# Maxima over the keys of a streamed cross attention: transposes on TensorE replaced by a GpSimd partition all-reduce

**Trace summary.** The page is one execution under the profiler, slowest core; times in us unless marked ns, Lnnn a source line. Parts: engine busy times, 40 slices in busy tenths (PEclk is TensorE's granted clock), DMA queues, the critical chain, the costliest instruction groups (busy, mean ns, idle before and its releaser), DMA issues. The chain is left out here.

```text
span 1546.6 us, 19705 instructions
## 1 busy us (share of the span) xinstructions
PE 1442.0 (93%) x6882; PEld 1143.7 (74%) x6882; DVE 1072.9 (69%) x1532; ACT 724.2 (47%) x1252; POOL 345.9 (22%) x320
## 2 busy tenths in 40 slices
PE   6999999999999999999999999999999987887458
PEld 4677888888888888888888888888888865664233
DVE  5355676767676767676767676767776767774976
ACT  4344444444444444444354545444444435644645
POOL 3221212221212122222221222222122222232520
PEclk9999999999999999999999999999999999997668
DMA  6462341334143423342434243424331344793000
GB/s 228 171 243 90 113 146 59 109 106 146 59 123 110 136 65 110 113 143 69 131 122 132 77 123 119 133 72 135 123 120 56 105 155 156 273 244 83 0 1 28
DMA packets 143426, 182.78 MB, mean 118 GB/s; under 512 B 12488, under 2 KB 82632, under 8 KB 143328
## 3 DMA queue, kind: packets, MB, share of 16 engines
q1 hardware_dynamic: 140640, 178.90, 36.2%
q0 software_dynamic: 2688, 2.62, 1.1%
HBM read 147.40 MB, written 36.70 MB: 119 GB/s over the span
## 5 line engine op out<-in xcount | busy, mean ns | idle before, releaser
L688 DVE TENSOR_TENSOR p_lo<-scores,p_hi 128x512 fp32r<-128x512 f32 (+1 forms) x208 | 272.0, 1308 | 275.4 <-ACT p_hi L629 275.4
L761 POOL TENSOR_TENSOR acc<-scores,acc 128x512 f32<-128x512 f32 (+1 forms) x176 | 229.2, 1302 | 794.4 <-ACT scores L622 794.3
L98 PE MATMUL psum<-p_hi,nat_hi 128*128 128x512 f32 (+1 forms) x832 | 338.2, 406 | 11.5 <-DVE p_lo L688 9.8
L622 ACT ACTIVATE scores<-scores 128x512 f32<-128x512 f32 (+1 forms) x208 | 131.3, 631 | 454.2 <-DVE scores L681 454.2
L98 PE MATMUL psum<-aq_hi,ct_hi 128*128 128x512 f32 (+1 forms) x832 | 329.0, 395 | 0.0
L100 PE MATMUL psum<-p_hi,nat_lo 128*128 128x512 f32 (+1 forms) x832 | 327.6, 394 | 0.0
L99 PE MATMUL psum<-p_lo,nat_hi 128*128 128x512 f32 (+1 forms) x832 | 326.7, 393 | 0.0
L100 PE MATMUL psum<-aq_hi,ct_lo 128*128 128x512 f32 (+1 forms) x832 | 325.4, 391 | 0.0
L99 PE MATMUL psum<-aq_lo,ct_hi 128*128 128x512 f32 (+1 forms) x832 | 324.9, 390 | 0.0
L98 PEld LDWEIGHTS psum<-p_hi,nat_hi 128*128 128x128 f32 (+1 forms) x832 | 157.8, 190 | 45.5 <-DVE p_lo L688 14.2
L100 PEld LDWEIGHTS psum<-p_hi,nat_lo 128*128 128x128 f32 (+1 forms) x832 | 157.6, 189 | 34.9
(11 more groups left out here) (209 smaller groups left out, 1428.7 us busy)
## 6 DMA issues: line engine op xcount, KB each, us to landing
nat_raw<-in_ctx SPq DMA_DIRECT2D x192, 256.0 KB
rawt<-in_ctx SPq DMA_DIRECT2D x96, 256.0 KB
aq_raw<-in_L_ffn_w SPq DMA_DIRECT2D x64, 256.0 KB, 3.4
ctx_sums<-ostage SPq DMA_DIRECT2D x16, 1024.0 KB, 6.3
sums_raw<-ctx_sums SPq DMA_DIRECT2D x32, 512.0 KB, 7.1
absorbed_q<-stage SPq DMA_DIRECT2D x32, 448.0 KB, 3.1
aq_raw<-absorbed_q SPq DMA_DIRECT2D x56, 256.0 KB, 3.3
w_quantised<-w_out SPq DMA_DIRECT2D x32, 128.0 KB, 3.0
```

Of the source, the lines that this page charges most:

```text
L98: mm(out, wh, xh, start=first, stop=False)
L622: act.activation(scores[0:r, n % SCORES, :], scores[0:r, n % SCORES, :], ACT.Exp).then_inc(s_exp, 1)
L688: dve.tensor_tensor(p_lo[0:r, n % PTILES, :], scores[0:r, n % SCORES, :], p_hi[0:r, n % PTILES, :], ALU.subtract).then_inc(s_plo, 1)
L761: pool.tensor_tensor(acc[0:r, u % 2, :], scores[0:r, n % SCORES, :], before, ALU.add).then_inc(s_sum, 1)
```

**Starting point.**

| | before |
|---|---|
| median of 3 runs (lowest to highest) | 1545.41 us (1544.43 to 1549.83) |
| profiled execution: its time, its span | 1548.86 us, 1546.6 us |
| TensorE matmul busy | 1442.0 us (93%) |
| VectorE busy | 1072.9 us (69%) |
| ScalarE busy | 724.2 us (47%) |
| GpSimd busy | 345.9 us (22%) |
| subtraction p_lo 128x512, VectorE, L688 | mean 1308 ns, x208 |
| subtraction nat_lo 128x512, VectorE, L694 | mean 684 ns, x208 |

**Task.**

```python
def _L0_xattn_ref(x, context, ln_gamma, ln_beta, w_q, w_kv, w_out, b_out, gate):
    xn = _layernorm(x, ln_gamma, ln_beta)
    q = (xn @ w_q).reshape(B, SQ, NUM_HEADS, DIM_HEAD)      # 16 heads of 64
    kv = context @ w_kv
    k, v = jnp.split(kv, 2, axis=-1)
    ...
    scores = jnp.einsum('bqhd,bkhd->bhqk', q * SCALE, k)
    attn = jax.nn.softmax(scores, axis=-1)                  # over 1601 keys
    out = jnp.einsum('bhqk,bkhd->bqhd', attn, v).reshape(B, SQ, INNER)
    out = out @ w_out + b_out
    return out * jnp.tanh(gate[0])

x = x + _L0_xattn_ref(_layernorm(x), ctx_1024, ...)
x = x + _L0_attn_ref(_layernorm(x), ...)    # causal self attention, 16 heads, bfloat16
x = x + _L0_ffn_ref(_layernorm(x), ...)     # feed-forward net with quantised operands
```

**Change tried.** The two rounds of transposes that bring a unit's maximum over the partitions (t_max_rows, v_mcol, t_max_cols) and the copy out of PSUM (a_max) are gone. One `partition_all_reduce` of mx on GpSimd writes mb instead. mx and mb have two buffers each, the ring of scores has two tiles more, and to make room some buffers of the prologue and of the tail are placed elsewhere; the split pieces of the tail that start early are two instead of three. The denominators keep their transposes.

```diff
-SCORES = KT + LEAD
+SCORES = KT + LEAD + 2
...
-                ("mx", [P, HALF], F32), ("mb", [P, HALF], F32),
+                ("mx", [P, 2, HALF], F32), ("mb", [P, 2, HALF], F32),
...
-    def a_max(act, u):
-        act.wait_ge(s_mb, u + 1)
-        if u:
-            act.wait_ge(s_sub, KT * u)
-        act.activation(mb[:, :], banks[MISC], ACT.Copy).then_inc(s_mb_out, 1)
...
         if k == 1:
-            if u:
-                dve.wait_ge(s_mb, u)
+            if u >= 2:
+                dve.wait_ge(s_mb, u - 1)
             before = scores[:, (n - 1) % SCORES, :]
         else:
             dve.wait_ge(s_mx, (KT - 1) * u + k - 1)
-            before = mx[0:r, :]
-        dve.tensor_tensor(mx[0:r, :], scores[0:r, n % SCORES, :], before, ALU.max).then_inc(s_mx, 1)
-
-    def v_mcol(dve, u):
-        dve.wait_ge(s_mt, u + 1)
-        dve.tensor_reduce(col[:, 0, :], banks[MISC].rearrange("p (j n) -> p j n", j=4), AX.X, ALU.max).then_inc(s_mcol, 1)
-        dve.wait_ge(s_mcol, u + 1)
-        dve.tensor_copy(mx[:, :].rearrange("p (j n) -> p j n", j=4),
-                        col[:, 0, :].unsqueeze(2).to_broadcast([P, 4, P])).then_inc(s_mrep, 1)
+            before = mx[0:r, u % 2, :]
+        dve.tensor_tensor(mx[0:r, u % 2, :], scores[0:r, n % SCORES, :], before, ALU.max).then_inc(s_mx, 1)
 
     def v_sub(dve, n):
-        r = kr(n % KT)
-        dve.wait_ge(s_mb_out, n // KT + 1)
-        dve.tensor_tensor(scores[0:r, n % SCORES, :], scores[0:r, n % SCORES, :], mb[0:r, :], ALU.subtract).then_inc(s_sub, 1)
+        u, r = n // KT, kr(n % KT)
+        dve.wait_ge(s_mb, u + 1)
+        dve.tensor_tensor(scores[0:r, n % SCORES, :], scores[0:r, n % SCORES, :], mb[0:r, u % 2, :], ALU.subtract).then_inc(s_sub, 1)
...
+    def g_max(pool, u):
+        pool.wait_ge(s_mx, (KT - 1) * (u + 1))
+        if u >= 2:
+            pool.wait_ge(s_sub, KT * (u - 1))
+        pool.partition_all_reduce(mb[:, u % 2, :], mx[:, u % 2, :], P, bass.bass_isa.ReduceOp.max).then_inc(s_mb, 1)
...
-    def t_max_rows(pe, u):
-        pe.wait_ge(s_mx, (KT - 1) * (u + 1))
-        if u >= 2:
-            pe.wait_ge(s_rec, u - 1)
-        for j in range(4):
-            ins = pe.transpose(banks[MISC][:, j * P:(j + 1) * P], mx[:, j * P:(j + 1) * P], ident[:, :])
-        ins.then_inc(s_mt, 1)
-
-    def t_max_cols(pe, u):
-        pe.wait_ge(s_mrep, u + 1)
-        for j in range(4):
-            ins = pe.transpose(banks[MISC][:, j * P:(j + 1) * P], mx[:, j * P:(j + 1) * P], ident[:, :])
-        ins.then_inc(s_mb, 1)
-
     def t_den_rows(pe, u):
         pe.wait_ge(s_sum, (KT - 1) * (u + 1))
-        pe.wait_ge(s_mb_out, min(u + 2, UNITS))
-        if u == UNITS - 1:
+        if u:
             pe.wait_ge(s_rec, u)
...
-    EARLY = 3
+    EARLY = 2
...
             pro["pool"](pool)
+            g_max(pool, 0)
             for n in range(TILES):
                 if n % KT:
                     g_sum(pool, n)
+                if n % KT == KT - 3 and n // KT < UNITS - 1:
+                    g_max(pool, n // KT + 1)
```

More of the change, by code:

```diff
@@ L241, in prologue @@
         ("wk_second_hi", [P, HALF_J, D], F32R), ("wk_second_lo", [P, HALF_J, D], F32R)))
-    assert end <= mem.offset["ostage"]
-    stage = mem.put("stage", [P, RING, NB, 2, SQ], F32, at=mem.offset["ostage"])
+    stage = mem.put("stage", [P, RING, NB, 2, SQ], F32, at=end)
     half_bytes = C * HALF * 4
@@ L246, in prologue @@
     wka_lo = mem.put("wk_first_lo", [P, HALF_J, D], F32R, at=mem.offset["aq_lo"] + half_bytes)
-    wk_raw_a = mem.put("wk_raw_first", [P, C, HW], F32, at=mem.offset["ostage"] + (RING - 2) * NB * 2 * SQ * 4)
+    wk_raw_a = mem.put("wk_raw_first", [P, C, HW], F32, at=end + (RING - 2) * NB * 2 * SQ * 4)
     gb = M["gb"]
@@ L531, in attention @@
     s_sc, s_out = sem("scores_done"), sem("scores_copied")
-    s_mx, s_mt, s_mrep = sem("max_step"), sem("max_transposed"), sem("max_repeated")
-    s_mcol, s_mb, s_mb_out = sem("max_column"), sem("max_broadcast"), sem("max_broadcast_copied")
+    s_mx, s_mb = sem("max_step"), sem("max_over_keys_ready")
     s_sub, s_exp, s_phi, s_plo = sem("shifted"), sem("exp_done"), sem("p_hi_ready"), sem("p_lo_ready")
@@ L854, in pe_slot @@
             pro["absorb"](pe, m)
-        if n % KT == 0 and 0 < n <= TILES:
-            t_max_rows(pe, n // KT - 1)
         if g >= 0 and g % KT == KT - 1:
@@ L860, in pe_slot @@
             t_pv(pe, g)
-        if n % KT == 0 and 0 < n <= TILES:
-            t_max_cols(pe, n // KT - 1)
         if g >= 0 and g % KT == KT - 1:
@@ L867, in act_slot @@
         n = g + AHEAD
-        if n % KT == 1 and KT < n <= TILES + 1:
-            a_max(act, n // KT - 1)
         if g > 0 and g % KT == 0:
@@ L908, in dve_slot @@
             v_w_scales(dve)
-        if n % KT == 0 and 0 < n <= TILES:
-            v_mcol(dve, n // KT - 1)
         if exists(n) and n % KT:
@@ L952, in attention @@
     piece_hi, piece_lo = early[:EARLY] + late[:SPLITS - EARLY], early[EARLY:] + late[SPLITS - EARLY:]
-    xr = rawt
+    x1 = xr = rawt
     bout = mem.put("b_out", [P, D], F32, at=mem.offset["mx"])
@@ L957, in attention @@
     M["sb"] = mem.put("sb", [P, 4, D], BF16, at=mem.offset["acc"] - 4 * D * 2)
-    (M["w2q"], x1), _ = mem.run(spare, (("w2q", [P, C, HID], BF16), ("x1", [P, RT, D], F32)))
+    (M["w2q"], M["b1"], M["b2"]), _ = mem.run(spare, (("w2q", [P, C, HID], BF16), ("b1", [P, HC], F32), ("b2", [P, D], F32)))
     M["x1"] = x1
@@ L988, in cross_sp_early @@
         sp.dma_start(xr[:, :, :], dram["x"]).then_inc(s_x[0], 16)
-        sp.wait_ge(s_mb_out, UNITS)
+        sp.wait_ge(s_mb, UNITS)
         sp.dma_start(bout[:, :], row_of(A["L0_xattn_b_out"], D)).then_inc(s_gate, 16)
@@ L1257, in self_attention @@
     w2t = mem.put("w2t", [P, HC, D], BF16, at=mem.offset["wv_raw"])
-    (b1, b2), _ = mem.run(mem.offset["rawt"], (("b1", [P, HC], F32), ("b2", [P, D], F32)))
+    b1, b2 = M["b1"], M["b2"]
     (h, ht, flat, qkv), _ = mem.run(mem.offset["aq_hi"], (
@@ L1273, in self_attention @@
     assert end <= mem.offset["sb"]
-    M["w2t"], M["b1"], M["b2"] = w2t, b1, b2
+    M["w2t"] = w2t
     (M["f_h"], M["tile_max"]), _ = mem.run(mem.offset["w1q"], (("f_h", [P, RT, D], F32), ("tile_max", [P, HC], F32)))
```

**Estimate beforehand.** The prediction took TensorE to bound the kernel in the attention slices: 1545.4 us less 14.4 for removed transposes plus about 1 for a lost early split buffer gave 1532 us, range 1526 to 1600.

**Outcome.** New time over old: 0.9949, so faster.

| | before | after |
|---|---|---|
| median | 1548.92 us (7 runs, 1544.43 to 1549.83) | 1539.25 us (7 runs, 1536.12 to 1542.96) |
| span of the profiled execution | 1546.6 us | 1537.4 us |
| VectorE, ScalarE, GpSimd busy | 1072.9, 724.2, 345.9 us | 1051.7, 716.6, 398.5 us |

The ratio of the means is 0.9949, 95% interval 0.9935 to 0.9963: about 8 us faster, where 13 us had been forecast. The forecast started from 1545.4, the median of the first three of them.)

What follows compares the result with a forecast made beforehand.

Steps and rivals of the forecast that it cites:

- What bounds the kernel, and what the transposes cost: Attention slices: TensorE is busy throughout; removing two transpose groups of 0.45 us in each of 16 half batches saves 14.4 us.
- What the all-reduce takes: GpSimd, each half batch: seven combining steps of 1.29 us plus 5.7 us of issue, 14.7 us in all.
- How much time there is: Last maximum to denominator transposes, less two partial sums of 1.29 us each: about 18.6 us, leaving 4 us to spare.
- the sum: Whole kernel: 1545.4 - 14.4 + 1 = 1532 us, with nothing counted for VectorE and ScalarE work removed.
- strongest way to slower: All-reduce takes 25.7 us with issue; TensorE waits 7.1 us at each of 16 denominators, 114 us in all, giving 1645 us.
- The other fears: Tail: about 1 us for one split buffer less; half batches: GpSimd contention delaying p_lo, 1 us each taking back the gain.
- one early split buffer less in the tail: Tail: one split buffer fewer that starts early may cost about 1 us, an estimate.
- The longer spans that it feared: VectorE subtraction beside a GpSimd sum takes 1.36 us against 0.68; p_lo late by 1 us per half batch cancels the gain.

**Why the prediction was right in its direction and wrong in its size.**

The main cause of the result: the maximum's transposes gone from TensorE are worth their 14 us, and about 8 us net of that were lost again at one place, the sixteenth and last all-reduce, where GpSimd's idle time of 12.05 us made TensorE wait 9.99 us. With the maximum of the last unit (half batch) alone taken by transposes again, the kernel took 1531.45 us, ratio 0.9889 to before, against 0.9949 for the change as it is. The lead of 14.7 us at the last maximum less 8 us leaves 6.7 us, within the measured gain's interval (0.9935 to 0.9963, 5.7 to 10.1 us).

**What bounds the kernel, and what the transposes cost: right.** The forecast took 0.45 us for each group of four transposes, 14.4 us in all. Between the denominators of the first and of the fourteenth unit the kernel after gained 11.4 us (its lead went from 3.3 to 14.7 us), 0.44 us for each of 26 groups. Of the 3.3 us two units' groups explain 1.8; the rest arises before or at the start of the loop and stays open. With a plain copy in place of each all-reduce, which leaves out the maximum over the partitions, the kernel took 1531.84 us, ratio 0.9894, about 16 us. The column maxima and PSUM copies that left VectorE and ScalarE cannot be seen apart from this.

**What the all-reduce takes: the estimate was wrong in its parts.** The all-reduce was put at seven passes of 1.29 us and 5.7 us of issue, 14.7 us. The reduction took 2.06 us. The 5.8 us of issue ran from the end of GpSimd's last sum (707.02 in one inner unit), in part while it would wait for the maximum anyway, so that in this unit the result, mb, is there 5.4 us after the last maximum. What the estimate lacked is the second pause: 7.1 us pass between such an all-reduce and the next sum, although both waiting sums have their exponentials by then. From the last maximum to the end of the sums it was 16.7 us in that unit (709.53 to 726.24). That this came near the forecast's 14.7 us and 2.6 us for the two sums is chance. The Trainium skill, "GPSIMD Engine Reference", section "Instruction dispatch", states that the first call of freshly loaded code pays a load of approximately 6 us, without an instruction of its own in the profile. The trace agrees in length for the pause ahead of the reduction, 5.8 us; the pause behind it was longer, 7.1 us. That code is loaded anew at each all-reduce is a reading, which no row shows.

**How much time there is: this step failed.** The forecast took the time from a unit's last maximum to the denominator transposes, less the two sums, from one inner unit, 18.6 us, and used it for all sixteen; by it the all-reduce fitted with 4 us to spare and no waiting entered the sum. In an inner unit each slot holds the scores of a tile too. After the last tile's scores there are none, the slots shrink by those matmuls, and TensorE came for the sums 9.5 us after the last maximum (1231.87 to 1241.41) instead of 20. The trace of the kernel before had it: 1246.55 to 1258.10, 11.5 us, less the two sums 9.0 us. Against that stand 19.5 us for GpSimd's chain (1231.87 to 1251.35). So TensorE waited once, 9.99 us; the sum had no wait, and the forecast's strongest way to slower had one at each of sixteen denominators. (Only fifteen have an all-reduce ahead of them, since the first unit's runs before the loop.)

**Why 12 us and not 7 there.** In the same time the next stage's loads (2 MB of wv, 1 MB of x) fill the DMA engines, share 1.02. With these loads issued behind the sums the pause was 7.03 us, TensorE's wait 5.22 us, and the kernel took 1535.56 us, ratio 0.9914.
**The other fears.** The forecast gave 1 us for one early split buffer less in the tail: with the placement of buffers alone the kernel measured 1545.57 us against 1546.63, ratio 0.9991 (0.9978 to 1.0003), no difference clear of noise. The longer spans that it feared from GpSimd and VectorE working at once are there: a VectorE subtraction that ran into the last all-reduce took 1.53 us instead of 0.68, and the two sums behind an inner all-reduce, with VectorE at work, took 4.19 us instead of 2.6. That the one engine slows the other is read from the overlap in time alone. It cost no wait of TensorE at the denominators of an inner unit, where 3.5 us were left.

**What to carry to other kernels.**

When work moves to an engine that is off the critical path, check its time against the nearest consumer in the last round of the loop too: here the slots were shorter there, and the time read in the middle (20 us) was about twice what the last round had (9.5 us). Count an all-reduce between elementwise GpSimd instructions with a pause on both sides, not only with its own span, and look at which queued work of the same engine stands behind it. Keep bulk loads out of the stretch in which that pause is on the critical path, or leave the last round on the old path.

**What the runs showed of the hardware.**

- A GpSimd all-reduce (max) over 128 partitions of 512 float32 columns took 1.80 to 2.31 us in 16 cases, less than two elementwise passes of 1.29 us. Between elementwise instructions it had a pause of 5.7 to 6.7 us ahead of it. The pause behind it was 6.7 to 8.3 us in the inner units, and 12.05 us beside 3 MB of loads with the DMA engines full (share 1.0); with these loads issued later it was 7.03 us at the same place.
- TensorE's granted clock was 1.00 before its wait of 9.99 us, and 0.82 and then 0.50, the lower level of 1.2 GHz, in the later part of the wait and behind it. Its 65x512 matmuls took 0.63 instead of 0.40 us. In the change the fall came ahead of twelve such matmuls, which then started 0.43 us apart instead of 0.23. The kernel before and the one with the copy had their fall to 0.50 behind the same twelve, at shorter waits of TensorE (2.55 and 2.54 us). So the low clock left little further loss: from the denominator transposes of the fifteenth unit to those of the last it was 59.6 us in the change (1251.4 to 1311.0), 59.0 us before (1258.1 to 1317.1) and 59.4 us with the copy (1240.7 to 1300.1).
